# Operand buffers of a graph convolution and mixture-of-experts kernel moved to chosen rests modulo 2048 bytes

**Trace summary.** One profiled execution on the slowest core, in us unless ns is written; L12 is line 12 of the kernel. 1 busy time (PEld: TensorE's weight loads), 2 busy tenths in 40 slices (PEclk: granted clock), 3 DMA queues, 4 the chain that ended last, 5 costly groups with the idle time before them and its releaser, 6 DMA issues.

```text
span 1335.3 us, 21802 instructions
## 1 busy us (share of the span) xinstructions
PE 1305.0 (98%) x7401; PEld 1132.9 (85%) x7401; DVE 846.3 (63%) x1545; ACT 731.6 (55%) x1166; POOL 380.1 (28%) x462
## 2 busy tenths in 40 slices
PE   6999999999999999999999999999999999999996
PEld 5788878888888888878889998988989889898995
DVE  6555455554456544567676767768677686776863
ACT  6788842323223232244645656757677576765772
POOL 3333222221122211234323223313323233223221
PEclk9999999999999999999999999999999999999998
DMA  9999855544455544367619757385834877742231
GB/s 353 375 386 391 305 197 135 135 104 123 130 126 135 132 98 131 98 183 213 190 17 297 217 145 219 64 252 145 257 70 89 248 213 194 221 136 47 64 56 24
DMA packets 128036, 230.79 MB, mean 173 GB/s; under 512 B 21040, under 2 KB 59696, under 8 KB 127968
## 3 DMA queue, kind: packets, MB, share of 16 engines
q1 hardware_dynamic: 105888, 175.34, 42.3%
q0 software_dynamic: 22080, 54.58, 16.7%
HBM read 257.63 MB, written 30.96 MB: 216 GB/s over the span
## 4 chain that ended last, share of the span: by engine, by line
PE 81%; DVE 4%; ACT 1%; issue 1%; DMA 1%; POOL 0%; SPq 0%; DVEq 0%; ACTq 0%; POOLq 0%
PE bank L1452 26%; PE bank L1454 25%; PE bank L1453 25%; PE bank L1573 2%; PE bank L1489 1%; PE bank L1510 1%; DMA a_raw<-adj_t_in 1%; PE bank L1601 1%; DVE w_lo L1229 0%; DVE h_lo L1265 0%; DVE a_lo L1065 0%; ACT bank L956 0%; DVE hot L1132 0%; DVE stat L1090 0%; ACT w_hi L929 0%
## 5 line engine op out<-in xcount | busy, mean ns | idle before, releaser
L1452 PE MATMUL bank<-zs,a_hi 128*128 128x512 f32 x676 | 268.2, 397 | 1.9 <-DVE zs L1058 1.2
L1454 PE MATMUL bank<-zs,a_lo 128*128 128x512 f32 x676 | 264.2, 391 | 0.0
L1453 PE MATMUL bank<-zs,a_hi 128*128 128x512 f32 x676 | 263.2, 389 | 0.0
L1452 PE MATMUL bank<-xe_hi,w_hi 128*128 128x256 f32 x832 | 234.1, 281 | 1.1 <-DVE xe_lo L1242 0.7
L1454 PE MATMUL bank<-xe_hi,w_lo 128*128 128x256 f32 x832 | 233.6, 281 | 0.0
L1453 PE MATMUL bank<-xe_lo,w_hi 128*128 128x256 f32 x832 | 233.6, 281 | 0.0
L773 POOL DMA_INDIRECT out_rows<-y_sb,list_r x51 | 90.7, 1778 | 414.9 <-DVE y_sb L1260 389.6
L939 ACT ACTIVATE w_hi<-w_raw 128x1024 fp32r<-128x1024 f32 x124 | 129.5, 1062 | 127.2 <-PE bank L1454 124.1
L1235 DVE TENSOR_TENSOR w_lo<-w_raw,w_hi 128x1024 fp32r<-128x1024 f32 x124 | 150.4, 1221 | 71.3 <-ACT w_hi L939 70.9
L1065 DVE TENSOR_TENSOR a_lo<-a_raw,a_hi 128x512 fp32r<-128x512 f32 (+1 forms) x182 | 116.8, 648 | 123.2 <-ACT a_hi L904 122.4
L904 ACT ACTIVATE a_hi<-a_raw 128x512 fp32r<-128x512 f32 (+1 forms) x182 | 108.3, 597 | 154.7 <-PE bank L1454 137.3
(11 more groups left out here) (218 smaller groups left out, 2122.9 us busy)
## 6 DMA issues: line engine op xcount, KB each, us to landing
w_raw<-we_in SPq DMA_DIRECT2D x248, 512.0 KB
row_in<-adj_in SPq DMA_DIRECT2D x52, 832.0 KB, 7.0
a_raw<-adj_t_in SPq DMA_DIRECT2D x156, 256.0 KB, 3.3
x_in<-x_in SPq DMA_DIRECT2D x52, 256.0 KB, 5.2
be_sb<-be_in POOLq DMA_DIRECT2D x31, 256.0 KB, 5.8
out_rows<-x_in POOLq DMA_DIRECT2D x26, 256.0 KB, 3.9
xln<-x_n POOLq DMA_DIRECT2D x26, 256.0 KB, 4.7
a_raw<-adj_t_in SPq DMA_DIRECT2D x26, 128.0 KB, 3.8
```

The source lines that it names most:

```text
L1452: pe.matmul(dst, a_h, b_h, start=start, stop=False)
L1453: pe.matmul(dst, a_h, b_l, start=False, stop=False)
L1454: return pe.matmul(dst, a_l, b_h, start=False, stop=stop)
```

**Starting point.**

| what | value |
|---|---|
| time, median of 3 runs | 1334.79 us (1334.24 to 1335.13) |
| the profiled execution, its own time | 1336.93 us |
| its span | 1335.3 us |
| TensorE matmuls busy | 1305.0 us, 98% |
| weight loads busy | 1132.9 us, 85% |
| VectorE, ScalarE, GpSimd busy | 846.3, 731.6, 380.1 us |

**Task.**

```python
def gnn(x, adj, w):                      # x: 3327 x 512, adj: 3327 x 3327
    A = adj + jnp.eye(adj.shape[0])
    d_inv_sqrt = jax.lax.rsqrt(jnp.sum(A, axis=1))
    A_hat = A * d_inv_sqrt[:, None] * d_inv_sqrt[None, :]
    return jax.nn.elu((A_hat @ x) @ w)

def ffn(xf, gw1, gb1, gw2, gb2, we1, be1, we2, be2):   # 8 experts, 512 -> 1024 -> 512
    gate = jax.nn.softmax(jax.nn.relu(xf @ gw1 + gb1) @ gw2 + gb2)
    top_w, top_idx = jax.lax.top_k(gate, 2)
    combine = scatter(top_idx, jax.nn.softmax(top_w))
    for e in range(8):
        h = jax.nn.gelu(xf @ we1[e] + be1[e], approximate=False)
        out = out + combine[:, e:e + 1] * (h @ we2[e] + be2[e])
    return out

x = x + gnn(layernorm(x), adj, w)
x = x + ffn(layernorm(x), ...)
```

**Patch.** Some groups of buffers get a new start. `align(rest)` moves the next buffer up to the next address whose remainder modulo 2048 is `rest`. No instruction is changed apart from its addresses. By the sizes in the listing, the distances between stationary and moving operand, modulo 512 bytes (slices within a stationary buffer lie multiples of 512 apart), are:

| product | columns moved | before | after |
|---|---|---|---|
| aggregation, `a` and `zs` | 512 | 0 | 256 |
| projection, `nt` and `w` | 512 | 0 | 128 |
| router, `gw1` and `xt` | 256 | 0 | 64 |
| hidden, big step, `w1` and `xe` | 256 | 64 | 256 |
| hidden, small step, `xe` and `w1` | 512 | 64 | 256 |
| outward, `h` and `w2` | 512 | 0 | 128 |

```diff
--- before.py
+++ after.py
@@ -72,7 +72,7 @@
 RING = 4
 X_RING = 3
 
-
+ROW = 2048
 LISTS = 4
 Step = namedtuple("Step", "n row side small nth set at")
 
@@ -111,6 +111,9 @@
             t = nc.alloc_sbuf_tensor_at(name, shape, dt, offset=arena[0])
             arena[0] += size
             return t
+
+        def align(rest=0):
+            arena[0] += (rest - arena[0]) % ROW
 
         def sem(name):
             return ctx.enter_context(nc.semaphore(name))
@@ -128,12 +131,14 @@
         tok_id = at("tok_id", [P, NT], I32)
         base0 = at("base0", [P, E], F32)
         base = at("base", [P, E], F32)
+        align()
         common_end = arena[0]
 
 
 
 
         zs = at("zs", [P, NT, 2, D], F32R)
+        align(256)
         a_raw = at("a_raw", [P, RING, CW], F32)
         a_hi = at("a_hi", [P, RING, CW], F32R)
         a_lo = at("a_lo", [P, RING, CW], F32R)
@@ -216,9 +222,11 @@
 
             return nc.alloc_sbuf_tensor_at(name, shape, dt, offset=place)
 
+        align()
         nt_at = arena[0]
         nt_hi = at("nt_hi", [P, 2, DC, P], F32R)
         nt_lo = at("nt_lo", [P, 2, DC, P], F32R)
+        align(128)
         w_at = arena[0]
         w_raw = over("w_raw", [P, DC, D], F32, w_at)
         w_lo = at("w_lo", [P, DC, D], F32R)
@@ -232,6 +240,7 @@
         gw1_raw = over("gw1_raw", [P, DC, GH], F32, arena[0])
         gw1_lo = at("gw1_lo", [P, DC, GH], F32R)
         gw1_hi = at("gw1_hi", [P, DC, GH], F32R)
+        align(64)
         xt_hi = at("xt_hi", [P, DC, 2 * P], F32R)
         xt_lo = at("xt_lo", [P, DC, 2 * P], F32R)
         g_t = at("g_t", [P, GC, 2 * P], F32)
```

**Forecast.** The prediction took TensorE to bound every stage the change touches. Possible gains and the hidden products' move to 256 bytes were judged to sum to about zero: 1334.8 - 1.8 = 1333 us, range 1320 to 1338.

**Outcome.** Change in run time: +0.88%.

The changed kernel takes 1347.0 us (1344.87 to 1347.47), beside 1334.96 us for the kernel before (medians of four executions each): the ratio is 1.0088, with a 95% interval of 1.0074 to 1.0103. It is slower, by 12 us. The profiled execution took 1347.28 us, its span is 1345.7 us.

A forecast was written before the change was run, and what follows sets the result against it.

The forecast's parts named there:

- TensorE bounds the kernel in every stage: Every stage the change touches: TensorE busy for 98% of the span, other engines and transfers counting only through 30 us idle.
- the reading that distance has no visible price: Matmuls in the trace before: equal against unequal operand starts differ by 2 to 5 ns with disagreeing signs, so no visible price.
- Its 394 ns for the small hidden product: Hidden product of small steps, 512 columns, operands 64 bytes apart: 394 ns, against 389 and 390 ns at equal starts.
- The 1.8 us that the sum took off: Whole kernel: likely sum zero or a little below, taken as 1.8 us off 1334.8 us.
- The strongest way to the other side: Big hidden products, 2496 matmuls: 256 bytes brings them from 281 to 283 ns, 5 us more, ending at 1340 us.
- the router's 283 ns: Router before the change: mean duration of its matmuls with 256 columns and operands at equal starts.
- The gain hoped for in the aggregation: Aggregation: up to 11 ns per matmul; over 3444 matmuls of 512 columns, outward product included, at most 38 us, small chance.
- The 11 ns: Aggregation: 226.7 ns per interval, less about 216 ns estimated for streaming 512 columns, leaves 11 ns of unknown origin.

**Why the prediction was wrong.**

The main cause of the measured outcome: two of the moves brought a pair of operands to a distance at which a matmul costs more. `h` went from 0 to 128 bytes off `w2`, and the 1416 matmuls of the outward product rose from 327.0 to 333.7 us, 6.7 us or 4.7 ns each. `xe` went from 64 to 256 bytes off `w1`, and the 2496 matmuls of the hidden products of big steps rose from 295.7 to 300.5 us, 4.9 us or 2 ns each. With `h` alone put back the kernel took 1339.55 us, with both put back 1334.3 us, and the kernel before with only these two distances changed took 1349.67 us. (The profiled execution of the last, 1351.34 us, also holds 3.8 us from the aggregation, where TensorE waited and the granted clock fell to 0.50.) The two prices don't simply add: with `xe` alone put back the kernel took 1336.22 us, as many of the hidden products then ran faster than in the kernel before (289.4 us in the profiled execution).

- The prediction said that TensorE bounds the kernel in every stage and that engines off it hardly count. That held: TensorE's busy time grew by 10.6 us and the span by 10.4 us, while its waits stayed the same. With all buffers moved up together the kernel took 1334.49 us, so new starts alone, for all engines and transfers, cost nothing that shows.
- The step that failed is the reading that distance has no visible price. The prediction compared products with equal and with unequal operand starts in the trace of before, found differences of 2 to 5 ns whose signs disagree, and concluded that equal starts cost nothing. Its 394 ns for the small hidden product was one of that product's three rows, and another shows 390. But the signs were real: moved from 0 to 64 bytes the router fell from 37.4 to 36.8 us, 2 ns in each matmul, and moved from 64 to 256 bytes the small hidden product fell by 1.7 ns in each. Equal or unequal is not the question; each product has dear and cheap distances of its own. The trace of before held two of them, 0 and 64 bytes, and the change went to 128 and 256, of which it could say nothing.
- The outward product's move to 128 bytes was given no price at all in the sum, without a reason of its own, and it cost the most: 6.7 us, with a mean duration of 395 ns and not 390. The 1.8 us that the sum took off had no row behind them; the largest gain in any product was the router's 0.6 us. With `h` at 256 bytes instead, it was back at 390 ns and the kernel at 1339.81 us.
- The strongest way to the other side, that the big hidden products go from 281 to the router's 283 ns and cost 5 us, is what happened: 283 ns and 4.9 us. That the router's figure, taken at 0 bytes, fits another product at 256 is a match that no run explains. This way had too small a chance, and the range ended at 1338 us, below the 1340 that it alone gave.
- The gain hoped for in the aggregation, up to 11 ns in each of 2028 matmuls, did not come: 471.1 us before and 471.2 after, with the distance moved from 0 to 256. The 11 ns came from setting 512 columns against 256 columns in hidden products that ran at 117.8 ns. In one place of the kernel before, shown at the end, 256 columns take 113.3 ns. The aggregation's 226.7 ns for 512 columns are twice that, so nothing is left over. Whether 512 columns can take less than 226.7 ns no run shows.

The Trainium skill, "TensorE: Matmul & The Clock Gate", section "Step-by-step: what each phase is for", says that TensorE reads its moving operand and its weights through two independent ports, so that loading the next weights takes no read bandwidth from the running matmul. If that were all, a load would cost the running matmul nothing at any distance. In these runs moving `h` by 128 bytes changed the time from 1347.0 to 1339.55 us, in whatever way it acts, and the measurement decides. The same page, section "Back-to-back issue gap", gives for an isolated warm matmul the column count over 2.4 GHz plus 2.5 ns; an estimate from that is 216 ns for 512 columns and 109 ns for 256. This case, with a load of weights for each matmul, doesn't come down to it: its lowest settled values are 226.7 and 113.3 ns, and its dear ones 233.3 and 120 ns.

How the distance acts is not shown. That a load of weights and the stream of the running matmul meet at the same place of the memory is argued from the addresses; no run had the one without the other. Which distances are cheap is known only for those tried: for the outward product 0 and 256 against 128, for the big hidden product 64 against 256, for the router 64 against 0.

**What to carry to other kernels.**

When matmuls follow one another without a wait, read the intervals between their starts, product by product: 2 to 5 ns that a busy share doesn't show were 5 to 7 us over 1416 and 2496 matmuls. Treat the distance in bytes between stationary and moving buffer as a parameter of each product, to be tried by moving one buffer at a time; a rule such as "keep them unequal" is no guide. A sensitivity read from the distances that a kernel happens to have says nothing of other distances, and a range should then hold a loss as large as the differences already seen.

**What was not expected of the hardware.**

- The matmuls settle into a repeating pattern. In the kernel before an outward product starts, after a long first interval, with about ten intervals between 224 and 236 ns and then repeats 227, 227 and 226 ns to its end; in the changed kernel most repeat about 229 and 238 ns from the second one on.
- One pair of distances can have two such patterns, at 117.8 and 113.3 ns, in one kernel. The kernel before has both. In its second big step five short matmuls that rank the router's picks, with 8 columns each, come between the matmuls of one hidden product; ahead of them 46 intervals take 5.42 us, 117.8 ns each, and behind them 33 take 3.74 us, 113.3 ns each:

```profile
656.56 0.28 PE L1453 MATMUL bank<-xe_lo,w_hi 128*128 128x256 f32 x1
...
661.98 0.28 PE L1454 MATMUL bank<-xe_hi,w_lo 128*128 128x256 f32 x1
...
662.56 0.28 PE L1454 MATMUL bank<-xe_hi,w_lo 128*128 128x256 f32 x1
...
666.30 0.28 PE L1454 MATMUL bank<-xe_hi,w_lo 128*128 128x256 f32 x1
```

- With `xe` alone put back in the changed kernel, 15 of the 25 big hidden products that run in one piece ran at the lower level in the profiled execution, which took 1333.35 us though its outward product was still dear. With `h` put back as well, all of them ran at the higher one, apart from the first, which a wait for other engines interrupts. What picks the level stays open; the break in the kernel before shows only that it can change within one product.
